# Queries left unnormalised in the delta rule, floors moved to the third level, logarithms joined by a predicated copy, and unread products ahead of three layers

## The chip, the cores and the metric

The kernel runs on the 8 cores of one Trainium2 chip. Two cores share one of four batch rows; there is no traffic between cores. The metric is the device time of the slowest core in microseconds.

## The reference, cut to what matters

Four layers, each `x = x + s * silu(ffn(xn))` with `xn = layernorm(x)` and `s` the layer's mixer of `xn`, on a row of 512 tokens by 256. The change touches layer 0, the head of layer 2 and above all layer 1.

```
# layer 0: state-space mixer
dt = softplus(dt_x @ W_dt.T + b_dt)            # = relu(z) + log(1 + exp(-|z|))
# layer 1: gated delta rule, 16 value heads of 128, 8 key/query heads
q, k = l2_norm(silu(conv(q))), l2_norm(silu(conv(k)))   # t / sqrt(sum(t*t) + 1e-6)
q = q * 128 ** -0.5
per token: S = S * a_t; u = (v_t - k_t S) * b_t; S = S + k_t u; o = q_t S
out = o * rsqrt(mean(o*o) + 1e-6) * w * silu(gate)      # rms norm of each head
# layer 1 ffn: 4-bit weights, unpacked in the kernel, gelu(gate) * up, down
```

The output of a head is linear in q, so a factor on q changes only the weight of the 1e-6 beneath the root of the output's norm.

## The kernel before, in words

Each engine has one instruction queue in program order, and semaphores join the queues; the order of the work is written out by hand per engine. PE is TensorE, DVE is VectorE, ACT is ScalarE, POOL is GpSimd, SP issues most DMAs.

At the head of a layer `norm_rows` (DVE) normalises the four tiles of rows, `turn_rows` (PE, L141) turns them, and `keep_turned` (ACT, L150) keeps them as `xn_fm`, feature by token. An f32 product shows as two records of PE; a transpose as one.

Layer 0 (`mamba_and_experts`): `xp` = W_x xn (L318), dt = W_dt xp (L322), router scores (L325). ACT makes exp(-|z|) (`small`), the logarithm (`logarithm`), DVE a short series for small arguments (`log1p_small`, L73 to L75) and joins the two (`log1p_join`, L80 to L84), for two halves k. Then 32 turns of a loop: ACT `da` (L492), POOL `dbx` (L515), DVE a scan (L617) and `hc` (L582), PE sums them; eight experts run between. The first experts' weights (`e_w`) come by DMA; PE's products for expert 0 (L360) wait for them, the broadcast rows of B (L338, ACT L458) are behind them. The 4-bit weights' first two units are unpacked early (`halve_unit`, `whole_unit`).

Layer 1 (`delta_rule_and_mlp`) runs four groups gi of four heads. A group projects q, k, v (L865), convolves on DVE (`conv`, L1590), and takes silu on ACT. The keys' norms go into rates; the queries are normalised outright: ACT squares (`square`, L1231), PE sums (`squares`, L960), ACT Ln and Exp (L1359, L1362), DVE multiplies (`norm`, L1820), and `norm` comes ahead of the grams that `beside_first(0)` issues. Per tile c of 128 tokens DVE builds L (`build_l`, L1604, L1608) and A (`build_a`, with the floor on G, L1625). POOL clears the triangles (`lower`, `upper`), copies columns (`first_columns`, L1479) and multiplies G by the queries. The triangular matrices are inverted two tiles at a time (pair 0, pair 1), in levels s = 0 to 6: PE transposes and multiplies (L908, L920, L924), DVE masks W (L1639), PE multiplies again (L934), DVE subtracts (L1653). `middle_*` and `beside_*` fill in other work at each level. In pair 1 the states of tiles 0 and 1 are computed (`key_state` L1035, `residue`, `solve`, `read_and_grow`), those of 2 and 3 after it. `value_rates` (L1814) multiplies the rates by the keys' norms. Per tile the output is squared (`read`), summed (`out_norm`, L1075), and gated. The next group's first projections and convolutions stand between the last tiles' work. `take_unit` (DVE), `unpack_unit` (ACT) and `finish_unit` (POOL, L226 to L236) unpack six units of MLP weights for each group.

```
inverse(0, middle_first, beside_first)
inverse(1, middle_second, beside_second)
```

## Time and profile before

| | |
|---|---|
| time before, median of 3 (lowest to highest) | 888.31 us (887.66 to 889.12) |
| the profiled execution's own time | 888.8 us |
| its span on the slowest core (core 6) | 887.1 us |
| spans of all cores | 882.0 to 887.1 us |
| mean granted TensorE clock of the cores | 0.951 to 0.957 |
| layer 0, layer 1, the rest (core 6, about) | 7 to 137, 138 to 639, 639 to 887 us |

The span runs from the first to the last instruction; the profiled execution's own time is 1.7 us more. Rows below are of core 6, and their times count from its first instruction.

### The profile page before, as it was taken

To read this page: it belongs to the slowest core of one execution; us is meant where nothing else is said; L and a number is where in the kernel's file an instruction comes from. 1 tells how busy PE (TensorE), PEld (TensorE's weight loads), DVE (VectorE), ACT (ScalarE), POOL (GpSimd) and SP (SyncE) were. 2 spreads that over 40 slices of the span, in tenths; PEclk is the share of its full clock that TensorE was granted. 3 is DMA by queue.
4 is the path that set the end of the run, shared out by engine and by line. 5 is a ranking of instruction groups with operands and counts; after the bars stand their busy time and mean duration, and the time that the engine had idled before them with its cause. 6 is when DMAs were issued, how large, how long until landed. Compare 5 with 4: busy or idle time off the path is not lost. (4 is left out here: it accounts for less than half of the span.)

```text
span 887.1 us, 12452 instructions; the slowest of 8 cores (882.0 to 887.1 us)
## 1 busy us (share of the span) xinstructions
PE 777.6 (88%) x4067; PEld 587.8 (66%) x4067; DVE 643.5 (73%) x1449; ACT 478.8 (54%) x964; POOL 283.1 (32%) x354
## 2 busy tenths in 40 slices
PE   3779976379899998999989999899698999899998
PEld 1334434256797767977669876698466887667777
DVE  5999987778777986779876698755535666568862
ACT  3766623866458664587645686533333343445551
POOL 0164420547757463555545545400110000000000
PEclk9989996789999999999999999999898999799999
DMA  6100004000100103001020030000199200300000
GB/s 164 61 1 0 1 0 126 25 0 25 72 25 1 48 1 97 25 1 48 1 96 24 1 105 1 0 2 1 29 378 296 110 1 1 107 1 0 1 2 12
DMA packets 17439, 41.99 MB, mean 47 GB/s; under 512 B 7392, under 2 KB 8960, under 8 KB 15328
## 3 DMA queue, kind: packets, MB, share of 16 engines
q1 hardware_dynamic: 15712, 30.86, 11.7%
q0 software_dynamic: 1664, 10.34, 3.3%
q8 instruction: 33, 0.54, 0.2%
q14 instruction: 30, 0.25, 0.1%
HBM read 36.67 MB, written 0.26 MB: 42 GB/s over the span
## 5 line engine op out<-in xcount | busy, mean ns | idle before, releaser
L1590 DVE SCALAR_TENSOR_TENSOR dr_qkv<-bank,dr_cw,dr_qkv 128x511 f32<-128x511 f32 (+2 forms) x96 | 71.2, 746 | 2.0
L1298 ACT ACTIVATE dr_X<-bank 128x256 f32<-128x256 f32 x96 | 35.9, 385 | 52.3 <-PE bank L920 52.1
L934 PEld LDWEIGHTS bank<-dr_W,dr_X 128*128 128x128 f32 x384 | 49.2, 191 | 22.0 <-DVE dr_W L1639 16.4
L865 PE MATMUL bank<-xn_fm,dr_wq 128*128 128x512 f32 x128 | 62.9, 616 | 0.0
L515 POOL TENSOR_TENSOR ma_dbx<-ma_u,ma_b_row 128x512 f32<-128x512 f32 x32 | 43.1, 1352 | 53.2 <-DVE ma_h L617 34.7
L934 PE MATMUL bank<-dr_W,dr_X 128*128 128x128 f32 x384 | 52.0, 278 | 7.9 <-DVE dr_W L1639 7.9
L1479 POOL COPY dr_Lc<-dr_L 128x256 f32<-128x256 f32 x96 | 53.6, 608 | 0.0
L1985 PE MATMUL bank<-e_part,e_w 128*128 128x512 f32 (+1 forms) x200 | 52.7, 407 | 0.4 <-DVE shared L2178 0.4
L334 PE MATMUL bank<-ma_hc,ident 128*128 128x512 f32 x64 | 36.3, 653 | 12.0 <-DVE ma_hc L582 12.0
L617 DVE TENSOR_TENSOR_SCAN ma_h<-ma_da,ma_dbx 128x512 f32<-128x512 f32 x32 | 45.6, 1424 | 1.5 <-POOL ma_dbx L515 0.4
L1653 DVE TENSOR_TENSOR dr_Yb<-dr_Ya,bank 128x256 f32<-128x256 f32 x48 | 20.3, 422 | 32.2 <-PE bank L934 31.7
L1985 PEld LDWEIGHTS bank<-e_part,e_w 128*128 128x128 f32 (+1 forms) x200 | 36.8, 192 | 8.9 <-DVE shared L2178 1.3
L2073 ACT ACTIVATE e_hp<-shared 128x512 fp32r<-128x512 f32 (+1 forms) x25 | 15.8, 633 | 47.6 <-DVE shared L2178 47.6
L1639 DVE TENSOR_TENSOR dr_W<-bank,dr_same 128x256 f32<-128x256 f32 x96 | 37.4, 417 | 4.2 <-PE bank L924 3.1
L2432 POOL MEMSET mla_wv<- 128x512 f32 x1 | 0.5, 526 | 112.0 <-POOLq L49 112.0
L865 PEld LDWEIGHTS bank<-xn_fm,dr_wq 128*128 128x128 f32 x128 | 23.5, 199 | 17.5 <-issue 17.1
L2175 DVE TENSOR_TENSOR shared<-shared,bank 128x512 f32<-128x512 f32 (+1 forms) x25 | 17.2, 688 | 24.4 <-PE bank L1985 23.2
L972 PE MATMUL bank<-xn_fm,nv_wgt 128*128 128x256 f32 x128 | 34.3, 393 | 0.0
L972 PE MATMUL bank<-xn_fm,nv_wup 128*128 128x256 f32 x128 | 34.2, 391 | 0.0
L1450 POOL TENSOR_SCALAR_AFFINE_SELECT dr_L<-dr_L 128x512 f32<-128x512 f32 x16 | 10.6, 663 | 73.7 <-DVE dr_L L1608 73.7
L2011 PE MATMUL bank<-e_w,e_hp 128*128 128x256 f32 (+1 forms) x200 | 32.0, 304 | 1.0 <-DVE e_hp L2127 1.0
L1085 PE MATMUL bank<-dr_wo,dr_o 128*128 128x256 f32 x128 | 30.7, 383 | 2.3 <-DVE dr_o L1748 1.2
(404 smaller groups left out, 2218.1 us busy)
## 6 DMA issues: line engine op xcount, KB each, us to landing
e_w<-in_e_w POOLq DMA_DIRECT2D x4, 1328.0 KB, 18.8
dr_wq<-in_dr_wq SPq DMA_DIRECT2D x4, 1024.0 KB, 5.7
e_w<-in_e_w POOLq DMA_DIRECT2D x1, 2560.0 KB, 27.1
e_w<-in_e_w SPq DMA_DIRECT2D x1, 2048.0 KB, 13.8
dr_wg<-in_dr_wg SPq DMA_DIRECT2D x4, 512.0 KB, 6.6
dr_wo<-in_dr_wo SPq DMA_DIRECT2D x4, 512.0 KB, 4.3
mla_wo<-in_mla_wo SPq DMA_DIRECT2D x1, 2048.0 KB, 11.6
mla_wqn<-in_mla_wqn SPq DMA_DIRECT2D x1, 1536.0 KB, 7.2
```

What stands on the lines that cost most here:

```text
L334: pe.matmul(y_ps[k][:], ident[:], hc[:, i % 4, :], start=(n == 0), stop=(n == NS - 1)).then_inc(sig["y_used"], 1)
L515: pool.tensor_tensor(dbx[:, i % 4, :], u[:, k, :], b_row[:, n % 3, :], ALU.mult).then_inc(sig["dbx"], 1)
L617: dve.tensor_tensor_scan(h[:, i % 2, :], da[:, i % DA, :], dbx[:, i % 4, :], 0.0, ALU.mult, ALU.add).then_inc(sig["h"], 1)
L865: last = pe.matmul(ps[TILE[i]][:], wq[:, k, i * P:(i + 1) * P], xn_fm[:, k, :], start=(k == 0), stop=(k == K2 - 1))
L934: last = pe.matmul(ps[WB[j]][:, HW + q * P:HW + (q + 1) * P], X[:, j, q, :], W[:, j, of_pair(q)], start=True, stop=True)
L972: last = pe.matmul(ps[MLP][:, n * HS:(n + 1) * HS], w_[:, gi % 2, k, f * P:(f + 1) * P], xn_fm[:, k, z_ * HS:(z_ + 1) * HS], start=(k == 0 ...
L1298: act.activation(X[:, j].rearrange("p q n -> p (q n)"), ps[XB[j]][:, 0:HW], ACT.Copy).then_inc(sig["xt"], 1)
L1479: pool.tensor_copy(Lc[:, j, s - 1, :].rearrange("p (h n b) -> p h n b", h=HG, n=1 << s), L[:, c].rearrange("p h (b two n) -> p h two n b", ...
L1590: ins = dve.scalar_tensor_tensor(out=qkv[:, i, n:], in0=ps[TILE[i]][:, 0:S - n], scalar=cw[:, i, 3 - n:4 - n], in1=qkv[:, i, n:], op0=ALU. ...
L1639: dve.tensor_tensor(blocks(W[:, j]), blocks(ps[WB[j]][:, 0:HW]), bc(same[s - 1][:], 2, 1 << s), ALU.mult).then_inc(sig["w"], 1)
L1985: last = pe.matmul(ps[2 * (u % 2) + n][0:rows(u), :], l, r, start=(i == 0), stop=(i == len(terms) - 1))
L2011: last = pe.matmul(half_bank(4, t), part_, w2[0:rows(u), u, :], start=(u == 0 and t % 2 == 0 and n == 0), stop=(u == NU - 1 and n == 1), s ...
```

## The change

- **Queries.** `squares`, the queries' `square`, Ln and Exp, and `norm` go. G is multiplied by unnormalised queries. ACT squares both query tiles at once, scaled by 128 times the root of 1e-6 (`query_squares`, level 1 of pair 1, in place), and DVE adds them to each tile's squared output (`with_query`, new, 16 in all) ahead of `out_norm`, which waits for `osum`; the constant under that root becomes 128 * 1e-12.
- **Order in layer 1.** The floors on G of tiles 0 to 2 move from the ends of `build_a` to the middle of level 3. `value_rates` moves from level 6 to level 1. The memset of the state moves from DVE to POOL behind `first_columns(0)`. `key_state(0)` waits for three value tiles, the fourth is waited for by `query_state(0)`. In group 0 the conv and silu of the queries come ahead of `rows_of_sums` and of the decays, `decay_rows` follow the grams, the first halves are written first, `finish_unit` 2 starts after the column sums, 3 between `upper` and `lower(2)`, 4 and 5 behind `first_columns(1)`; units 4 and 5 are taken at levels 2 and 4 and unpacked at 3 and 5.
- **Layer 0.** W_x is loaded first and on its own semaphore, the first codes from ACT's queue; `keep_turned` stands ahead of ACT's wait for the loads; half of the scores stand ahead of dt. `log1p_join`'s five operations on a half become three, the last a `copy_predicated` by a mask that ACT makes (`choice`); ACT takes over 1 + e (`sums`) and the second half's first step (`series_begin`). `join(1)` stands ahead of `hidden(0)`.
- **Unread products.** `stay_busy` issues n products of `ones` and `ident` that nothing reads: 11 ahead of and 5 behind layer 0's transposes, 14 and 5 in layers 1 and 2, and 26 ahead of group 0's inverse.

```
+def stay_busy(pe, g, n, bank=7):
+    for i in range(n):
+        pe.matmul(g["ps"][bank][:, 0:P], g["ones"][:], g["ident"][:], start=True, stop=True)
+def turn_rows(pe, g, ahead=0, behind=0):
     sig = g["ln_sig"]
+    stay_busy(pe, g, ahead)
     for t in range(NT):
         pe.wait_ge(sig["xn"], t + 1)
         for k in range(K2):
             last = pe.transpose(g["ps"][k][:, t * P:(t + 1) * P], g["s"][:, t, k::2], g["ident"][:])
     last.then_inc(sig["turned"], 1)
+    stay_busy(pe, g, behind)
...
-        pairs = [late[0], (wx[:], d["ma_wx"]), (wdt[:], d["ma_wdt"]), (bdt[:], d["ma_bdt"]), (na[:], d["ma_alog"]), (dp[:], d["ma_d"])]
+        pairs = [(wdt[:], d["ma_wdt"]), late[0], (bdt[:], d["ma_bdt"]), (na[:], d["ma_alog"]), (dp[:], d["ma_d"])]
...
-                load_codes(sp, packed, d, 0)
+                sp.dma_start(wx[:], d["ma_wx"]).then_inc(sig["wx_in"], 16)
...
-                turn_rows(pe, g)
-                pe.wait_ge(sig["load"], 16 * len(pairs))
+                turn_rows(pe, g, 11, 5)
+                pe.wait_ge(sig["wx_in"], 16)
...
+                pe.wait_ge(sig["load"], 16 * len(pairs))
+                scores((0, 1))
...
+                scores((2, 3)).then_inc(ex["lg"], 1)
...
+                load_codes(act, packed, d, 0)
                 norm_deviation(act, g, norm, g["ln_sig"])
                 act.preload_act_table_set("natural_log_exp_and_others")
+                keep_turned(act, g)
                 act.wait_ge(sig["load"], 16 * len(pairs))
                 act.activation(na[:], na[:], ACT.Exp).then_inc(sig["na"], 1)
                 act.wait_ge(sig["na"], 1)
                 act.mul(na[:], na[:], -1.0).then_inc(sig["na"], 1)
-                keep_turned(act, g)
-                for unit in range(EARLY_UNITS):
-                    halve_unit(act, packed, unit)
+                halve_unit(act, packed, 0)
...
+                halve_unit(act, packed, 1)
...
+                def sums(k):
+                    act.wait_ge(sig["ez"], k + 1)
+                    act.activation(wz[:, k, :], az[:, k, :], ACT.Copy, bias=1.0).then_inc(sig["w"], 1)
+                def series_begin(k):
+                    act.activation(dt[:, k, :], az[:, k, :], ACT.Copy, scale=-0.25, bias=1.0 / 3.0).then_inc(sig["tail"], 1)
+                def choice(k):
+                    if k == 0:
+                        act.wait_ge(ex["set"], 5)
+                    act.activation(mask[:, k, :], az[:, k, :], ACT.Relu, bias=least[:, 0:1]).then_inc(sig["mask"], 1)
...
-                    dve.tensor_scalar(wz[:, k, :], az[:, k, :], 1.0, None, ALU.add).then_inc(sig["w"], 1)
-                    dve.wait_ge(sig["w"], k + 1)
-                    log1p_small(dve, st, az[:, k, :], dt[:, k, :])
+                    e, series = az[:, k, :], dt[:, k, :]
+                    if k == 0:
+                        dve.wait_ge(sig["ez"], 1)
+                        st.link(dve.tensor_scalar(series, e, -0.25, 1.0 / 3.0, ALU.mult, ALU.add))
+                    else:
+                        dve.wait_ge(sig["tail"], 1)
+                    st.link(dve.tensor_tensor(series, series, e, ALU.mult))
+                    for c in (-0.5, 1.0):
+                        st.link(dve.scalar_tensor_tensor(out=series, in0=series, scalar=c, in1=e, op0=ALU.add, op1=ALU.mult))
                 def join(k):
                     dve.wait_ge(sig["lz"], k + 1)
-                    log1p_join(dve, st, az[:, k, :], wz[:, k, :], lz[:, k, :], dt[:, k, :])
+                    e, w_, ln_w, series = (t[:, k, :] for t in (az, wz, lz, dt))
+                    st.link(dve.scalar_tensor_tensor(out=w_, in0=w_, scalar=1.0, in1=e, op0=ALU.subtract, op1=ALU.subtract))
+                    st.link(dve.tensor_tensor(w_, ln_w, w_, ALU.subtract))
+                    dve.wait_ge(sig["mask"], k + 1)
+                    st.link(dve.copy_predicated(series, mask[:, k, :].bitcast(mybir.dt.int32), w_))
...
                 join(0)
+                join(1)
                 hidden(0)
-                join(1)
...
-                    def squares(i):
-                        pe.wait_ge(sig["sq"], at("sq", i - KG + 1))
-                        pe.matmul(ps[TILE[i]][:], ones[:], sq[:, i % 2, :], start=True, stop=True).then_inc(sig["ss"], 1)
...
+                            pe.wait_ge(sig["vt"], at("vt", CH - 1))
                         for h in range(KG):
                             last = pe.matmul(ps[KS][:, 2 * h * P:2 * (h + 1) * P], qkv[:, h, c * P:(c + 1) * P], flat(state[:, 2 * h:2 * h + 2, :]),
                                              start=True, stop=True)
...
                     def query_state(c):
                         pe.wait_ge(sig["qg"], at("qg", c + 1))
-                        if c >= 1:
+                        if c == 0:
+                            pe.wait_ge(sig["vt"], at("vt", CH))
...
-                        pe.wait_ge(sig["osq"], at("osq", c + 1))
+                        pe.wait_ge(sig["osum"], at("osum", c + 1))
...
                     k_tok(1)
-                    if gi == 0:
+                    if gi:
+                        mlp_down(gi - 1, 1)
+                    gram(0, False).then_inc(sig["kk_ps"], 1)
+                    pe.wait_ge(sig["kt"], at("kt", 1))
+                    gram(1, False).then_inc(sig["kk_ps"], 1)
+                    if gi:
+                        mlp_down(gi - 1, 2)
+                    else:
                         pe.wait_ge(pre["crow"], 1)
                         decay_rows(0, 0)
                         decay_rows(0, 1)
-                    if gi:
-                        mlp_down(gi - 1, 1)
-                    gram(0, False).then_inc(sig["kk_ps"], 1)
-                    squares(2)
-                    pe.wait_ge(sig["kt"], at("kt", 1))
-                    gram(1, False).then_inc(sig["kk_ps"], 1)
-                    squares(3)
-                    if gi:
-                        mlp_down(gi - 1, 2)
+                        stay_busy(pe, g, 26, 2)
...
+                    def query_squares():
+                        act.wait_ge(sig["qg"], at("qg", CH))
+                        act.wait_ge(sig["kk_ps"], at("kk_ps", CH))
+                        both = qkv[:, KG:QK, :].rearrange("p k n -> p (k n)")
+                        act.activation(both, both, ACT.Square, scale=P * EPS ** 0.5).then_inc(sig["qq"], 1)
...
+                        first_halves()
                         gates_and_rates()
                         act.wait_ge(sig["cw_in"], 16)
                         tap(0)
...
                         decay_of_start()
                         tap(1)
                         tap(2)
+                        silu(0)
                         tap(3)
+                        silu(1)
...
+                    if gi:
+                        silu(2)
+                    key_square(0)
+                    key_square(1)
+                    if gi == 0:
+                        silu(2)
+                    silu(3)
+                    k_tok(0)
+                    k_tok(1)
+                    act.preload_act_table_set("natural_log_exp_and_others")
+                    if gi == 0:
                         decays(0, 0)
                         decays(0, 1)
-                        silu(2)
-                        silu(3)
-                        square(2)
-                        square(3)
-                        first_halves()
-                    else:
-                        silu(2)
-                        key_square(0)
-                        key_square(1)
-                        silu(3)
-                        square(2)
-                        k_tok(0)
-                        square(3)
-                        k_tok(1)
-                    act.preload_act_table_set("natural_log_exp_and_others")
-                    for i in range(KG, QK):
-                        act.wait_ge(sig["ss"], at("ss", i - KG + 1))
-                        st.mark(act.activation(ps[TILE[i]][:], ps[TILE[i]][:], ACT.Ln, bias=eps[:, 0:1]))
-                    st.wait()
-                    for i in range(KG, QK):
-                        act.activation(ps[TILE[i]][:], ps[TILE[i]][:], ACT.Exp, scale=-0.5, bias=qb[:, 0:1]).then_inc(sig["rn"], 1)
                     key_norms()
...
-                        if gi == 0 and 1 <= s <= NU - NEXT:
-                            unpack_unit(act, packed, 0, NEXT + s - 1)
+                        if gi == 0 and s in (3, 5):
+                            unpack_unit(act, packed, 0, NEXT + s // 2 - 1)
...
+                        if s == 1:
+                            query_squares()
...
-                pool.wait_ge(pre["crow"], 1)
-                for u in range(EARLY_UNITS, NEXT):
-                    finish_unit(pool, packed, 0, u)
+                pool.wait_ge(pre["cum"], 1)
+                finish_unit(pool, packed, 0, EARLY_UNITS)
...
+                    if gi:
+                        pool.wait_ge(sig["qs"], at("qs", 0))
+                        pool.wait_ge(sig["s"], at("s", 0))
+                    pool.memset(state[:], 0.0).then_inc(sig["s"], 1)
                     upper(0)
                     upper(1)
...
+                    if gi == 0:
+                        finish_unit(pool, packed, 0, EARLY_UNITS + 1)
...
+                    first_columns(1)
                     if gi == 0:
                         for u in range(NEXT, NU):
                             finish_unit(pool, packed, 0, u)
-                    first_columns(1)
...
-                    dve.memset(state[:], 0.0).then_inc(sig["s"], 1)
...
+                    def floors(c):
                         dve.tensor_scalar(flat(G[:, c]), flat(G[:, c]), LEAST, None, ALU.max).then_inc(sig["g"], 1)
...
+                            value_rates()
...
+                            floors(3)
...
-                        if s == 6:
-                            value_rates()
+                        if s == 3:
+                            for c in range(CH - 1):
+                                floors(c)
...
+                    def with_query(c):
+                        dve.wait_ge(sig["osq"], at("osq", c + 1))
+                        dve.wait_ge(sig["qq"], at("qq", 1))
+                        four = osq[:, c % 2, :].rearrange("p (k two n) -> p k two n", k=KG, two=2)
+                        dve.tensor_tensor(four, four, bc(qkv[:, KG:QK, c * P:(c + 1) * P], 2, 2), ALU.add).then_inc(sig["osum"], 1)
...
+                        conv(2)
+                        conv(3)
                         rows_of_sums()
                         decay_of_start()
-                        conv(2)
-                        conv(3)
...
-                    norm(2)
-                    norm(3)
...
+                    with_query(3)
+                    gate(3)
...
-                turn_rows(pe, g)
+                turn_rows(pe, g, 14, 5)
```

## Rows read from the trace of the kernel before

**Rows 1.** Page, part 1 (busy time, share, instructions) and one group of part 5.
```profile
PE 777.6 (88%) x4067; PEld 587.8 (66%) x4067; DVE 643.5 (73%) x1449; ACT 478.8 (54%) x964; POOL 283.1 (32%) x354
...
L865 PE MATMUL bank<-xn_fm,dr_wq 128*128 128x512 f32 x128 | 62.9, 616 | 0.0
```
**Rows 2.** Waits of PE, 290 to 403 us (group 1): total, times, longest.
```profile
PE bank L908 <- DVE dr_Y L1653: 2.4, 1, 2.4
PE bank L1035 <- DVE dr_vtok L1703: 1.5, 1, 1.5
```
**Rows 3.** Timeline of layer 0's head: start, us, instruction, [idle before <- releaser].
```profile
14.69 3.70 PE L318 MATMUL bank<-xn_fm,ma_wx 128*96 128x512 f32 x4 [2.14 <-ACT xn_fm L150]
...
23.48 2.98 DVE L75 SCALAR_TENSOR_TENSOR ma_dt<-ma_dt,ma_az 128x512 f32<-128x512 f32 x3
...
28.12 3.75 PE L360 MATMUL bank<-xn_fm,e_w 128*128 128x512 f32 x4 [1.76 <-DMA e_w<-in_e_w]
...
34.12 0.69 DVE L82 TENSOR_TENSOR ma_wz<-ma_wz,ma_dt 128x512 f32<-128x512 f32 x1
...
34.37 0.60 ACT L458 ACTIVATE ma_b_row<-bank 128x512 f32<-128x512 f32 x1 [2.75 <-PE bank L338]
...
43.34 1.95 ACT L492 ACTIVATE ma_da<-ma_dt,ma_na 128x512 f32<-128x512 f32 x3 [0.73 <-DVE ma_dt L571]
...
46.33 2.21 DVE L617 TENSOR_TENSOR_SCAN ma_h<-ma_da,ma_dbx 128x512 f32<-128x512 f32 x1 [0.40 <-POOL ma_dbx L515]
```
**Rows 4.** Timeline of layer 1's head and of group 0 as far as level 1.
```profile
144.83 3.60 PE L843 MATMUL bank<-nv_acc,xn_fm 128*128 128x32 f32 x16 [1.55 <-ACT xn_fm L150]
...
174.88 2.07 PE L960 MATMUL bank<-dr_sq,ones 128*128 128x512 f32 x2 [8.57 <-ACT dr_sq L1231]
...
177.91 0.75 DVE L1604 SCALAR_TENSOR_TENSOR dr_L<-dr_A,bank 128x256 f32<-128x256 f32 x2 [4.55 <-PE bank L892]
...
189.51 1.16 PE L934 MATMUL bank<-dr_W,dr_X 128*128 128x128 f32 x8 [1.85 <-DVE dr_W L1639]
```
**Rows 5.** Windows: us, busy PE, PEld, DVE, ACT, POOL, PEclk, DMA, GB/s.
```profile
144.80:148.20 3.40, 3.37 (x16) 3.40 (x17) 2.11 (x7) 0.00 (x0) 0.00 (x0) 0.50 0.80 159
338.00:340.00 2.00, 2.00 (x6) 1.55 (x6) 1.06 (x3) 0.89 (x1) 0.00 (x0) 0.50 0.94 363
```
**Rows 6.** Timeline: L934 at level 2 of group 0, then at levels 1 and 2 of group 1.
```profile
195.79 1.33 PE L934 MATMUL bank<-dr_W,dr_X 128*128 128x128 f32 x8 [2.30 <-DVE dr_W L1639]
...
306.97 1.16 PE L934 MATMUL bank<-dr_W,dr_X 128*128 128x128 f32 x8 [0.99 <-DVE dr_W L1639]
...
310.70 1.11 PE L934 MATMUL bank<-dr_W,dr_X 128*128 128x128 f32 x8
```
**Rows 7.** Timeline of the hand-over from pair 0 to pair 1, groups 0, 1 and 3.
```profile
218.54 1.05 PE L934 MATMUL bank<-dr_W,dr_X 128*128 128x128 f32 x8
...
229.86 1.05 PE L934 MATMUL bank<-dr_W,dr_X 128*128 128x128 f32 x8
...
331.41 2.50 DVE L1814 TENSOR_TENSOR dr_be_all<-dr_be_all,dr_kr 128x16 f32<-128x16 f32 x1
...
332.59 1.05 PE L934 MATMUL bank<-dr_W,dr_X 128*128 128x128 f32 x8
...
345.20 1.05 PE L934 MATMUL bank<-dr_W,dr_X 128*128 128x128 f32 x8
...
563.25 1.05 PE L934 MATMUL bank<-dr_W,dr_X 128*128 128x128 f32 x8
...
574.19 1.05 PE L934 MATMUL bank<-dr_W,dr_X 128*128 128x128 f32 x8
```
**Rows 8.** Durations by line: ns min/median/max, then first and last start.
```profile
L1712 DVE TENSOR_TENSOR dr_kd<-dr_ktok,dr_dcol x12: 681/775/1530, 234.6 to 611.1; 128x512 f32<-128x512 f32 x12
```
**Rows 9.** Timeline of layer 2's head.
```profile
640.50 1.98 PE L141 MATMUL bank<-ident,s_mix 128*128 128x128 f32 x8 [6.46 <-DVE s_mix L126]
...
643.75 5.38 PE L2020 MATMUL bank<-xn_fm,shared 128*128 128x512 f32 x8 [1.27 <-ACT xn_fm L150]
```

79 lines of the change are left out of this document (39 added, 40 removed).

## The prediction

> **What bounds the kernel now.** The page comes first [rows 1]: PE is busy for 88% of the span, DVE for 73%, and no other engine comes near. A busy PE is not yet a bound, so the waits of PE over one whole group of layer 1 come next [rows 2]: they add to little over 5 us in 115, the two largest shown being 2.4 us at the hand-over from pair 0 to pair 1 and 1.5 us for the values. A group is thus PE's queue in program order; what shortens it is a product less, a wait less, or a stretch less at half clock. The timelines of the heads are read last [rows 3, 4, 9], because there PE waits long, and slow durations stand beside the waits. PE has two levels, 2.4 and 1.2 GHz. At half clock a record of 512 columns takes 3.70/4, so about 0.85 us back to back, and at full clock half of that (a whole record, its drain with it, has a mean of 0.62 us [rows 1, 3]); sixteen records of 32 columns take 3.60 us, 0.225 each, at a granted clock of 0.50 [rows 4, 5]. In layer 0's head the granted clock reads 1.00 while the durations are the slow ones; I go by the durations.
>
> The sum is made against the profiled execution's 888.8 us; it lies 0.5 us over the median of 888.3, which I take off at the end.
>
> **Layer 0.** W_x no longer waits for all loads and `keep_turned` no longer for the last small one, so the product that starts at 14.69 can start about 1 us sooner. That does not set the end: DVE is busy from unpacking until its loop. There `small` loses one operation of 0.43 us on each half and one of 0.43 us on the second, and `join` two of five, at 0.69 to 0.75 us each [rows 3]. The new `copy_predicated` is in no row: from below the 0.42 us of a one-input operation, from above the 0.75 us of one with two inputs; I take 0.7, being nearest to it in operands, and keep 4 x 0.1 us. DVE saves 1.3 + 2.8 us and reaches the loop some 5 us earlier. What is late next is ACT: the row of B at 34.37 stands behind the products of expert 0, which wait for their weights until 28.12; behind that row come four loads of function tables and two silus ahead of the second `da` at 43.34, which waited only 0.73 us for DVE [rows 3]. The weights are issued two DMAs sooner (0.9 us), so the second `da` comes at 42.4, and the second scan right behind it instead of at 46.33: **-3.8 us**, bounds -1.5 (the weights land no earlier and ACT's five added operations of 0.6 us get in the way) and -5. The loop behind it is DVE's and keeps the gain. Nothing is charged for the 11 and 5 unread products (16 x 0.45 = 7.2 us at most), since PE waits for the rows until 10.5 and its product's new start is not what DVE waits for, nor for the first codes' two issues on ACT, which hold its first table load by under 1 us in a wait.
>
> **Layer 1, head and group 0.** The 16 small records of L843 at full clock save half of their 3.60 us, 1.5 us net of a little delay. The larger thing is PE's wait of 8.57 us for the queries' squares, behind which the second gram stands; DVE waits 4.55 us for that gram, and the first L934 starts at 189.51 [rows 4]. With the squares gone, `build_l(1)` comes behind the decays at about 169.4 instead of 177.91. Against this stand the 26 unread products, two records each: 0.225 us a record at half clock, about 0.11 at full, so 5.8 us if PE is fast, 11.7 if slow throughout. I put their start, behind `decay_rows`, at 165.2; PE has had little to do by then, and I take half of the way between the two prices and less, 7.8 us, so they end at 173, 1.5 us after the triangles are ready. Two tiles' transposes, four tiles' grams, level 1's transposes and first products, the decay rows and a projection are some 6.4 us of PE at full clock, so level 1's L934 comes at 179.4: **-10.1 us**, bounds -7 and -12. At level 2 group 0 takes 195.79 - 189.51 = 6.28 us where group 1 takes 3.73 [rows 4, 6], since ACT unpacks a unit ahead of the decays; that unit moves to level 3: **-2.1 us** after 0.4 us for its new place. At level 5 it delays a gate that PE waits for: **+1.5 us**. The hand-over to pair 1 takes 11.32 us (218.54 to 229.86) [rows 7]; with `first_columns(1)` ahead of two unpacked units and without `value_rates` I take 8.5: **-2.8 us**.
>
> **Hand-over, groups 1 to 3.** It takes 12.61 us in group 1 (332.59 to 345.20) and 10.94 in group 3 (563.25 to 574.19); group 2 is like group 1 [rows 7]. In all three, `value_rates`, an operation on 16 elements, takes 2.50 us while POOL copies columns, the convolution behind it and the next Y are late, and PE waits 2.4 us for Y [rows 2, 7]. In groups 1 and 2 PE then falls to half clock, 0.50 at 338 [rows 5], which is the 1.7 us between the two kinds. Without the wait I take 8.5 us for each: -4.1 - 4.1 - 2.4 = **-10.6 us**; bounds -7 (the wait goes, the slow stretches stay) and -12. At level 1 `value_rates` costs 0.2 us or one collision; +0.6 us in three groups.
>
> **Heads of groups 1 to 3.** The norm takes two operations of 0.68 us off DVE, the memset 0.48, the floors 0.6 each ahead of level 1's W, for which PE waits 0.99 us [rows 6]; PE loses two products of 0.86 us, 1.7 us in all, of which the chain DVE-POOL-PE gives back part. I take -2.05 us each, **-6.2 us**. The three floors come back in the middle of level 3, 1.3 us, into a wait of 0.5 us and a slack of 1.1 us; so nothing is gained or lost there. If that cover is gone it is +0.8 us a group. POOL's memset of 0.5 us lies in its wait for A.
>
> **Values.** `key_state(0)` no longer waits for the fourth value tile (1.5 us [rows 2]), but `query_state(0)` does, 0.86 us behind it: -0.75 us in four groups, **-3.0 us**.
>
> **The added squares.** `query_squares`, an ACT operation of 1,024 elements, about 1.1 us, lies in ACT's idle 2.5 us of level 1. The 16 adds of `with_query` lie nearest to L1712, two inputs from SBUF, 0.68 to 1.53 us [rows 8]. For tile 1 the add lies in a wait. For tile 0 I take +0.2 us (four times), for tile 2 +0.35 (three times). For tile 3 it stands ahead of `gate(3)` and two convolutions, and the last product waits for the sum behind them: +1.4 us at three transitions (0.7 alone, 2.0 if POOL is met twice). Together **+6.1 us**, bounds +2 and +12.
>
> **A rule on this.** L1814 takes 2.50 us for 16 elements while POOL copies, and L1712 goes up to 1.53 us [rows 7, 8]. The Trainium skill (SBUF — State Buffer, Who interferes with whom) says that a VectorE operation with both inputs in SBUF and a GpSimd operation that reads SBUF exclude each other for the whole instruction; by that rule `with_query` could each time wait for a POOL operation, and the sum would be that of the second rival below. The trace agrees that such a delay exists.
>
> **Layer 2.** Here the unread products speak against the change. PE enters the layer at about 639, and its transposes started at 640.50 [rows 9]. 14 unread products take 6.3 us at half clock; I take 5.5 us, as PE turns fast within them, so the transposes start at 644.4, four us later. They then take 1 us instead of 1.98, and L2020 3.5 us instead of 5.38 [rows 9]; the end of L2020 moves by **+1.2 us**, bounds 0 and +3.
>
> **Sum.** -3.8 - 10.1 - 2.1 + 1.5 - 2.8 - 10.6 + 0.6 - 6.2 - 3.0 + 6.1 + 1.2 = -29.2 us. 888.8 - 29.2 = 859.6; less 0.5, **859.1 us**. Its own range from the bounds, which will not all fall on one side, is 852 to 866.
>
> **Rivals.**
> First, the groups keep their length. DVE is 73% busy [rows 1], and what it loses at the head it may want again at levels 2 to 4; the hand-over then keeps its waits for another reason. Of the 10.6 and 6.2 us half goes, and the 1.1 us of slack too: +8.4 + 3 x 0.8 = +10.8, **870 us**. For it: W at level 1 is already awaited [rows 6]. Against: the 2.50 us operation is plainly seen ahead of the wait [rows 7]. Chance 0.17.
> Second, every add meets POOL and lies on the path: 16 x 1.53 = 24.5 us instead of 6.1, **877.5 us**. For it: [rows 8]; against: the median is 0.775, and POOL idles in much of pair 1. Chance 0.06.
> Third, the unread products never raise the clock. Then 26 of them take 11.7 instead of 7.7 us, the half clock of rows 4 stays (1.5), layer 2 loses 3 more and 1.9 on L2020: +10.4, **869.5 us**. For it: PE stayed at 0.50 through the whole of L843's run [rows 4, 5]. Against: after the slow stretch at 338 it was fast again for L934 at 345.20, 1.05 us for eight [rows 5, 7]. Chance 0.08.
> Fourth, on the other side: the adds are priced like L1814, 2.50 us each [rows 7]. 40 us on the path instead of 6.1 makes **893 us**. From 2.3 us an add ((29.2 + 6.1)/16 = 2.2) the kernel is slower. Against: L1814 meets an unbroken chain of copies, the adds do not. Chance 0.02.
> Fifth, more is gained: adds hidden (-4), the triangles not held up by the unread products (-1.5), layer 0 at its bound (-1.2) and hand-overs at theirs: **851 us**. Chance 0.12.
> The forecast has the remaining 0.55.
>
> **Range and chances.** 850 to 873 us leaves out some 0.17. What a measurement of this kernel tells from no change is about 0.2%, 1.8 us. All cases but the fourth are faster; with something for what I have not seen: faster 0.95, same 0.02, slower 0.03.
>
> **What would show it.** L934 at level 1 of group 0 about 10 us earlier (with layer 0's 3.8 on top); the hand-overs near 8.5 us, L1814's successor at 0.2 us, no half clock there; no L1820, L960, L1359; the last L1085 of a group later against its `gate(3)`; the transposes of layer 2 about 4 us behind the layer's start and L2020 in 3.5 us. I am wrong if the unread products end after the triangles by more than 2 us, if `with_query` averages over 1 us, or if PE finds another wait at levels 3 and 4.

## The result, and the profile after

The changed kernel takes 863.2 us (863.0, 863.2, 863.6), the kernel before 888.0 (four: 886.7 to 889.1). The ratio is 0.9722, interval 0.9703 to 0.9741: 24.8 us faster. The forecast was 859.1, its own range 852 to 866, the wide one 850 to 873.

The page's part 1, the slowest core, and the projection's group, as in [rows 1]:
```profile
PE 776.3 (90%) x4211; PEld 594.4 (69%) x4211; DVE 636.9 (74%) x1447; ACT 469.6 (55%) x947; POOL 284.5 (33%) x358
...
L917 PE MATMUL bank<-xn_fm,dr_wq 128*128 128x512 f32 x128 | 62.4, 612 | 0.0
```
PE is as busy as before, in a span 26 us shorter; what went are its waits. A core differs from another by up to 4.4 us, so I measure stages from start to start of the same products (L986 after, L934 before) in every core of the profiled execution and take the median over cores. In a fourth execution (920.9 us), and in most of the experiments', some cores ran at a lower clock and took longer; only cores with a granted clock above 0.96 are counted there.

| stage, us | before | after | change | forecast |
|---|---|---|---|---|
| start to the last scan of layer 0 | 127.1 | 122.6 | -4.5 | -3.8 |
| from there to level 1 of group 0 | 60.1 | 49.1 | -11.0 | -10.1 |
| group 0, level 1 to 2 | 6.28 | 6.22 | -0.1 | -2.1 |
| group 0, level 2 to 3 | 5.26 | 5.91 | +0.6 | 0 |
| group 0, level 3 to 6 | 17.0 | 18.8 | +1.8 | +1.5 |
| hand-over, group 0 | 11.32 | 10.51 | -0.8 | -2.8 |
| hand-overs, groups 1 to 3 (mean of 24 before) | 3 x 11.91 | 3 x 8.70 | -9.6 | -10.6 |
| pair 1, level 1 to 2 (values), four groups | 4 x 7.48 | 6.72, 3 x 6.62 | -3.3 | -3.0 |
| pair 1's last level to the next level 1, three times | 3 x 48.5 | 3 x 49.0 | +1.4 | -6.2 and +6.1 less what lies in groups |
| group 3's last level to layer 3's transposes | 160.5 | 160.5 | 0.0 | +1.2 |

Layer 0's head, after, core 1, against [rows 3] (start, us, instruction, idle before it):
```profile
12.85 1.88 PE L328 MATMUL bank<-xn_fm,ma_wx 128*96 128x512 f32 x4
...
26.36 3.75 PE L377 MATMUL bank<-xn_fm,e_w 128*128 128x512 f32 x4 [7.90 <-DMA e_w<-in_e_w]
...
31.48 0.74 DVE L618 COPY_PREDICATED ma_dt<-ma_mask,ma_wz 128x512 f32<-128x512 int32 x1
...
41.45 1.35 DVE L666 TENSOR_TENSOR_SCAN ma_h<-ma_da,ma_dbx 128x512 f32<-128x512 f32 x1
```
W_x is done in 1.88 us instead of 3.70, and the copy costs 0.74 where I took 0.7. The products of expert 0, which wait for their weights, start 1.8 us sooner in this core than in core 6 before; but over the eight cores their start varies by about 2 us, and the median goes from 26.5 to 26.1 only, 0.5 us sooner where I took 0.9.

Layer 1's head, against [rows 4]:
```profile
140.90 1.94 PE L895 MATMUL bank<-nv_acc,xn_fm 128*128 128x32 f32 x16 [2.00 <-ACT xn_fm L159]
...
160.24 7.65 PE L139 MATMUL bank<-ident,ones 128*128 128x128 f32 x52
...
166.53 0.63 POOL L1487 TENSOR_SCALAR_AFFINE_SELECT dr_L<-dr_L 128x512 f32<-128x512 f32 x1 [1.40 <-DVE dr_L L1650]
...
167.72 1.04 PE L960 MATMUL bank<-ident,dr_L 128*128 128x128 f32 x8
...
173.98 1.16 PE L986 MATMUL bank<-dr_W,dr_X 128*128 128x128 f32 x8
```
Windows of the same core, columns as in [rows 5]: across L895, then over the first and the later part of the unread products:
```profile
140.90:142.80 1.90, 1.90 (x17) 1.90 (x18) 0.00 (x0) 0.94 (x2) 0.00 (x0) 1.00 0.58 70
160.24:163.50 3.26, 3.26 (x19) 3.26 (x17) 2.75 (x8) 3.25 (x11) 0.00 (x0) 0.53 0.00 0
163.50:167.70 4.20, 4.20 (x38) 4.20 (x37) 2.51 (x11) 1.66 (x6) 1.81 (x4) 0.96 0.02 4
```
The 52 records took 7.65 us (forecast 7.8), nearly all of the first 3.3 us at 1.2 GHz; L895 runs at 2.4 GHz, in 1.94 us instead of 3.60. The triangle of tile 1 is ready at 167.16 (166.53 + 0.63), and the products on the triangles start at 167.72, when the unread products are through: they are held up by 0.56 us in this core, by 0.1 to 1.3 us over the eight.

The hand-over of group 1, against [rows 7], and PE's waits in the group, against [rows 2] (in all, times, longest):
```profile
318.54 1.05 PE L986 MATMUL bank<-dr_W,dr_X 128*128 128x128 f32 x8
...
327.24 1.05 PE L986 MATMUL bank<-dr_W,dr_X 128*128 128x128 f32 x8
```
```profile
PE bank L1124 <- DVE dr_osq L1798: 1.5, 1, 1.5
PE bank L960 <- POOL dr_L L1487: 1.0, 1, 1.0
PE bank L1134 <- DVE s_mix L1814: 0.9, 1, 0.9
PE bank L1094 <- DVE dr_vtok L1752: 0.7, 1, 0.7
PE bank L960 <- DVE dr_Y L1698: 0.2, 1, 0.2
```
The waits for Y (2.4) and for the values (1.5) are now 0.2 and 0.7; the longest left is the one for the added squares, which the change brought.

Group 0, level 1 to 2, the stage that gave nothing (against [rows 6]), then its hand-over:
```profile
176.13 1.27 POOL L238 TENSOR_TENSOR nv_wup<-nv_wup,shared 128x512 f32<-128x512 f32 x1
176.15 0.61 PE L976 MATMUL bank<-dr_Yb,dr_Lc 128*128 128x128 f32 x4
176.29 3.82 DVE L1650 TENSOR_SCALAR dr_L<-dr_L,dr_br 128x128 f32<-128x128 f32 x4
...
180.71 1.94 PE L986 MATMUL bank<-dr_W,dr_X 128*128 128x128 f32 x8 [2.84 <-DVE dr_W L1684]
...
207.86 3.10 DVE L1692 TENSOR_TENSOR dr_Ya<-ident,dr_W 128x256 f32<-128x256 f32 x2
```
DVE's scaling of tile 2's triangle lasts 3.82 us beside the unit that POOL now finishes here; elsewhere the same four operations take 0.88. PE waits 2.84 us behind it. Before the change it was ACT that was late at this place: its unit runs from 189.16 to 191.02, the decays stand behind it, and DVE waits for them (core 6, before):
```profile
189.16 0.72 ACT L215 ACTIVATE shared<-nv_m 128x512 f32<-128x512 int32 x1 [2.86 <-DVE nv_sg L206]
...
193.07 0.75 DVE L1604 SCALAR_TENSOR_TENSOR dr_L<-dr_A,bank 128x256 f32<-128x256 f32 x2 [1.94 <-ACT dr_A L1270]
```
At the hand-over after the change the two operations of Y take 3.10 us beside POOL's next unit; in group 1, with POOL idle, 1.14.

### The profile page after: what moved, and what is told of

Read it like the earlier page. It is cut to its first block and busy times, and to the rows that moved or that the text cites. A ratio compares the mean times of both kernels' runs of the same rounds, so it can differ in the third digit from the quotient of the medians.

```text
span 861.3 us, 12743 instructions; the slowest of 8 cores (856.9 to 861.3 us)
## 1 busy us (share of the span) xinstructions
PE 776.3 (90%) x4211; PEld 594.4 (69%) x4211; DVE 636.9 (74%) x1447; ACT 469.6 (55%) x947; POOL 284.5 (33%) x358
## 5 line engine op out<-in xcount | busy, mean ns | idle before, releaser
L1348 ACT ACTIVATE dr_X<-bank 128x256 f32<-128x256 f32 x96 | 36.1, 385 | 58.4 <-PE bank L972 58.2
L986 PEld LDWEIGHTS bank<-dr_W,dr_X 128*128 128x128 f32 x384 | 49.4, 194 | 20.2 <-DVE dr_W L1684 15.4
L554 POOL TENSOR_TENSOR ma_dbx<-ma_u,ma_b_row 128x512 f32<-128x512 f32 x32 | 43.6, 1368 | 49.1 <-DVE ma_h L666 34.7
L986 PE MATMUL bank<-dr_W,dr_X 128*128 128x128 f32 x384 | 53.4, 283 | 4.7 <-DVE dr_W L1684 4.5
L1516 POOL COPY dr_Lc<-dr_L 128x256 f32<-128x256 f32 x96 | 51.8, 594 | 0.0
L351 PE MATMUL bank<-ma_hc,ident 128*128 128x512 f32 x64 | 35.4, 639 | 10.4 <-DVE ma_hc L631 10.4
L139 PE MATMUL bank<-ident,ones 128*128 128x128 f32 x160 | 26.4, 340 | 14.4 <-PEq L49 14.4
L139 PEld LDWEIGHTS bank<-ident,ones 128*128 128x128 f32 x160 | 25.6, 254 | 14.9 <-issue 14.9
L2228 DVE TENSOR_TENSOR shared<-shared,bank 128x512 f32<-128x512 f32 (+1 forms) x25 | 17.2, 688 | 23.7 <-PE bank L2038 22.5
L1487 POOL TENSOR_SCALAR_AFFINE_SELECT dr_L<-dr_L 128x512 f32<-128x512 f32 x16 | 10.1, 634 | 72.1 <-DVE dr_L L1650 72.1
```

The source lines that it names most:

```text
L139: pe.matmul(g["ps"][bank][:, 0:P], g["ones"][:], g["ident"][:], start=True, stop=True)
L351: pe.matmul(y_ps[k][:], ident[:], hc[:, i % 4, :], start=(n == 0), stop=(n == NS - 1)).then_inc(sig["y_used"], 1)
L554: pool.tensor_tensor(dbx[:, i % 4, :], u[:, k, :], b_row[:, n % 3, :], ALU.mult).then_inc(sig["dbx"], 1)
L986: last = pe.matmul(ps[WB[j]][:, HW + q * P:HW + (q + 1) * P], X[:, j, q, :], W[:, j, of_pair(q)], start=True, stop=True)
L1348: act.activation(X[:, j].rearrange("p q n -> p (q n)"), ps[XB[j]][:, 0:HW], ACT.Copy).then_inc(sig["xt"], 1)
L1516: pool.tensor_copy(Lc[:, j, s - 1, :].rearrange("p (h n b) -> p h n b", h=HG, n=1 << s), L[:, c].rearrange("p h (b two n) -> p h two n b", ...
```

## Experiments

All are the changed kernel with one edit or with those of two runs together. "Cores" is the median span, over all executions, of the cores counted as said above (26 to 50 spans each); the changed kernel has 858.4. The times of stages are medians over such cores of the profiled execution, with the changed kernel's in brackets.

**1. POOL's unit 3 behind tile 2's mask.**
```diff
                     upper(1)
-                    if gi == 0:
-                        finish_unit(pool, packed, 0, EARLY_UNITS + 1)
                     lower(2)
                     upper(2)
+                    if gi == 0:
+                        finish_unit(pool, packed, 0, EARLY_UNITS + 1)
```


> The changed kernel with one move: in group 0 POOL finishes the MLP's unit 3 behind the mask of tile 2 instead of ahead of it. After the change, level 1 to level 2 of group 0 took 5.9 to 6.7 us where group 1 takes 3.8, and DVE's scaling of the triangle of tile 2 (four operations of 128 elements) lay 3.82 us long at 176.29 beside POOL's unit, against 0.88 us elsewhere. Theory A (the two exclude each other, and this took the place of ACT's unit, which the change had moved away): those four operations are back at 0.9 us, level 2 starts 2 to 2.9 us earlier, and POOL does the unit in its 6 us of waiting at 184.8 to 190.9; the time falls by 2 to 3 us, to about 861. Rival B (level 2 waits for something else, the exponentials of tile 2 on ACT or the products of PE): the four operations are short, level 2 starts where it did, the time is the same within 0.5 us. Rival C (the unit only moves its collision to the operations of level 3): level 2 is 2 to 3 us earlier and level 4 is not.

Level 1 to 2: 3.75 us (6.22). Level 2 to 3: 7.24 (5.91); 3 to 6: 20.3 (18.8). Cores 859.5. POOL's unit beside DVE's scaling was the cause of level 2's delay, and the collision moved, as rival C says. Core 1, level 2:
```profile
177.81 1.26 POOL L238 TENSOR_TENSOR nv_wup<-nv_wup,shared 128x512 f32<-128x512 f32 x1
177.94 1.41 DVE L214 TENSOR_SCALAR nv_m<-nv_code 128x512 int32<-128x512 int32 x1
179.15 1.32 POOL L240 TENSOR_TENSOR nv_wup<-nv_wup,shared 128x512 f32<-128x512 f32 x1
179.28 1.48 DVE L215 TENSOR_SCALAR nv_sg<-nv_code 128x512 int32<-128x512 int32 x1
...
181.14 1.16 PE L986 MATMUL bank<-dr_W,dr_X 128*128 128x128 f32 x8 [2.64 <-DVE dr_W L1684]
181.34 2.58 DVE L1670 TENSOR_SCALAR dr_G<-dr_G 128x512 f32<-128x512 f32 x3
```
Operations with one input, 0.42 us when alone, last about as long as POOL's product beside them and end with it or just behind it; the three floors (L1670) take 2.58 us instead of 1.09.

**2. As 1, and POOL waits ahead of units 4 and 5.**
```diff
                     if gi == 0:
+                        pool.wait_ge(sig["xy"], at("xy", NQ + 2))
                         for u in range(NEXT, NU):
```


> The kernel of the run before this one, and POOL waits for level 0 of the second pair before it finishes units 4 and 5 of group 0. In the changed kernel the first Y of the second pair (two operations with both inputs in SBUF) took 3.10 us at 207.86 while POOL worked at unit 4; in groups 1 to 3, where POOL is idle there, 1.14 to 1.25 us, and the hand-over takes 8.7 us against 10.5 to 10.9 in group 0. Theory A: the two operations take 1.2 us, the hand-over of group 0 falls to 8.7 to 9 us, 2 us come off on top of the run before, to about 859. Rival B (the later end of the units is paid elsewhere: POOL is busy with the next group's units all through pair 1, and DVE's and ACT's steps of those units wait for it): the hand-over is shorter by 2 us but the second pair is longer by 1 us or more, and the gain is under 1 us.

The two operations of Y take 1.15 us, as theory A says, but the hand-over is 12.55 us (10.51) and not shorter, and the next level of pair 1 takes 7.6 us (6.7); cores 862.2. DVE's take of the next group's first unit, ahead of W, waits 3.28 us for unit 4. Neither theory: it is rival B's mechanism, but more than the whole gain is paid back.

**3. ACT's gate ahead of its unit at level 5.**
```diff
                         elif s == 5:
+                            if gi == 0:
+                                gate(1)
+                                unpack_unit(act, packed, 0, NEXT + 1)
+                                silu(5)
+                            else:
+                                silu(5)
+                                gate(1)
```


> The changed kernel with ACT's order at level 5 of group 0 turned: the gate of tile 1 first, then the unpacked unit, then the silu. My forecast put +1.5 us on the unit at level 5, because it delays a gate that PE waits for; levels 3 to 6 of group 0 did take 1.8 us longer than before. Theory A (the gate is what PE waits for): PE's waits of 0.9 and 1.5 us for the gates go, level 6 starts 1.2 to 1.8 us earlier, 1.5 us off the time. Rival B (any 2 us of ACT at this level are late somewhere: the gate of tile 2 or the transposed blocks come late instead): under 0.5 us.

Levels 3 to 6: 17.2 us (18.8); hand-over 10.8 (10.5). Cores 857.3. Theory A: PE's waits for the gates are gone, and 0.3 of the 1.6 us is lost again at the hand-over. Of the forecast 1.5 us the cores show 1.1.

**4. Layer 2 without unread products** (`turn_rows(pe, g)` there).

> The changed kernel without the 14 and 5 unread products of layer 2. My forecast put +1.2 us on them (bounds 0 and +3): transposes 4 us later, the projection at full clock. In the changed kernel the transposes do start about 3.8 us later against the end of layer 1, take 1.0 us instead of 2.0, and the projection 3.67 us instead of 5.38. Theory A: without them the transposes start 4 us earlier and are slow again, and the end of the projection comes 0.5 to 1.5 us earlier: 1 us off the time. Rival B (what PE gains by its faster clock equals what it waits): no change within 0.5 us. Rival C (the clock stays low into the products behind the projection): 1 us slower.

Layer 2's head with them, then without (core 1 in both):
```profile
618.71 1.11 PE L149 MATMUL bank<-ident,s_mix 128*128 128x128 f32 x8
619.66 1.28 PE L139 MATMUL bank<-ident,ones 128*128 128x128 f32 x10
621.09 3.67 PE L2073 MATMUL bank<-xn_fm,shared 128*128 128x512 f32 x8
```
```profile
611.37 1.99 PE L149 MATMUL bank<-ident,s_mix 128*128 128x128 f32 x8 [6.44 <-DVE s_mix L126]
614.62 5.47 PE L2073 MATMUL bank<-xn_fm,shared 128*128 128x512 f32 x8 [1.27 <-ACT xn_fm L159]
```
Without them the transposes start 3.8 us earlier, counted from the end of layer 1, but take 0.9 us more, and from their end to layer 3's transposes it takes 120.8 us against 117.9. Cores 858.1: rival B, the two cancel.

**5. POOL's unit 3 back in the head.**
```diff
-                finish_unit(pool, packed, 0, EARLY_UNITS)
+                for u in range(EARLY_UNITS, NEXT):
+                    finish_unit(pool, packed, 0, u)
...
                     upper(1)
-                    if gi == 0:
-                        finish_unit(pool, packed, 0, EARLY_UNITS + 1)
                     lower(2)
```


> The changed kernel with POOL's unit 3 of group 0 back where it was before the change, in the head behind unit 2. In the run that moved it behind the mask of tile 2, level 1 to 2 fell from 6.2 to 3.75 us, but DVE's take of the next unit (0.41 us each) took 1.41 and 1.48 beside it and the three floors 2.58 instead of 1.09, and levels 2 to 6 became 2.8 us longer: nothing was left. In the head POOL idles for 10 us ahead of the first mask. Theory A (it is the place beside the loop's narrow operations that costs): level 1 to 2 takes 3.8 us, levels 2 to 6 take 24.7 as in the changed kernel, the head to level 1 is up by at most 0.5 us for the row sums and small products that the unit meets there; 2 to 2.4 us off, about 861. Rival B (the head is as tight: the sums of the keys and the triangles come late): the head is 1.5 us or more longer, the time the same.

Level 1 to 2: 3.69; 2 to 3: 5.18; 3 to 6 as it was. But from layer 1's transposes to level 1 it is 37.5 us (35.9), and from the last scan of layer 0 51.6 (49.1), cores 858.2: the levels are as in theory A, the head and the time as in rival B. The head's reason (core 5):
```profile
156.67 1.26 POOL L241 TENSOR_TENSOR shared<-shared 128x512 f32<-128x512 f32 x1
156.79 1.30 DVE L1600 CAST dr_crow_part<-nv_hid 32x256 bf16<-32x256 f32 x1
...
158.08 1.26 POOL L245 TENSOR_TENSOR nv_wup<-nv_wup,shared 128x512 f32<-128x512 f32 x1
158.12 1.50 DVE L1601 TENSOR_TENSOR nv_hid<-nv_hid,dr_crow_part 32x256 f32<-32x256 f32 x1
```
Two operations in the chain to the decay rows take 2.80 us instead of 0.69 (0.28 and 0.41).

**6. As 5, and unit 4 ahead of the decayed queries.**
```diff
                     upper(3)
+                    if gi == 0:
+                        finish_unit(pool, packed, 0, NEXT)
                     decayed_queries((0, 1))
```


> The kernel of the run before this one, with POOL's unit 4 of group 0 ahead of the decayed queries instead of behind the copies of columns, so that at the hand-over DVE's first Y of pair 1 meets copies of 0.5 us instead of products of 1.3 us. Theory A (each operation of DVE waits for the end of the one that POOL has in hand): the two operations take about 2 us instead of 3.10, the hand-over 9.4 us instead of 10.5, 1 us more off than the run before. Rival B (the copies are what the first products of pair 1 wait for, and they end 6 us later): the hand-over is as long or longer, by up to 2 us, and nothing is gained.

Hand-over 10.97 (10.51), levels 3 to 6 20.7 (18.8); cores 861.5. The number is rival B's, the mechanism is neither's. The take of unit 5 costs 2.6 us instead of 1.1, and the two operations of Y take 3.11 us (core 4):
```profile
200.76 6.22 POOL L1517 COPY dr_Lc<-dr_L 128x256 f32<-128x256 f32 x12
206.32 3.11 DVE L1692 TENSOR_TENSOR dr_Ya<-ident,dr_W 128x256 f32<-128x256 f32 x2
...
206.93 0.61 POOL L235 CAST nv_wdn<-nv_m 128x512 f32<-128x512 int32 x1
...
207.62 1.41 POOL L238 TENSOR_TENSOR nv_wdn<-nv_wdn,shared 128x512 f32<-128x512 f32 x1
```
Y meets only the last copies, which end at 206.98; the cast and the first product of unit 5 follow, and the second operation of Y ends at 209.43, behind that product.

**7. The rates of the values back at level 6.**
```diff
                             build_l(2)
-                            value_rates()
...
                         elif s == 6:
+                            value_rates()
                             conv(7, taps=(1, 2))
```


> The changed kernel with one part undone: the values' rates (one operation on 16 elements) back in the middle of level 6. My forecast put the whole of the hand-overs' gain, 10.6 us in groups 1 to 3 and 2.8 in group 0, on this operation and the half clock that its wait brings, less 0.6 us at level 1. Theory A: the hand-overs are 12.6, 12.6 and 10.9 us again (8.70 in the changed kernel), the operation takes 2.5 us beside POOL's copies, the time rises by 8 to 11 us, to about 873. Rival B (in the changed kernel POOL is earlier, since the queries are decayed without the norm and the columns are copied in time): the operation is short, at most 0.5 us each, and the time rises by 1 to 2 us.

Core 0, group 1:
```profile
314.06 2.63 DVE L1872 TENSOR_TENSOR dr_be_all<-dr_be_all,dr_kr 128x16 f32<-128x16 f32 x1
314.58 2.09 POOL L1516 COPY dr_Lc<-dr_L 128x256 f32<-128x256 f32 x5
315.24 1.05 PE L986 MATMUL bank<-dr_W,dr_X 128*128 128x128 f32 x8
318.86 1.55 PE L960 MATMUL bank<-ident,dr_L 128*128 128x128 f32 x8 [2.57 <-DVE dr_Y L1698]
...
327.98 1.05 PE L986 MATMUL bank<-dr_W,dr_X 128*128 128x128 f32 x8
```
The operation on 16 elements ends at 316.69, with the last of POOL's copies (316.67). Hand-overs of groups 1 to 3 are near 11.05 or near 12.75 us and nothing between, that of group 0 is 12.5 (10.5); cores 870.8, +12.4 us, and the three quickest executions took 877.7 to 878.8. Theory A in its mechanism, and more than its 8 to 11 us. The clock behind the same wait, in two cores:
```profile
326.00:328.00 2.00, 2.00 (x15) 1.85 (x14) 2.00 (x5) 1.38 (x2) 0.00 (x0) 1.00 0.96 383
```
```profile
322.00:324.00 2.00, 2.00 (x9) 1.82 (x8) 1.57 (x4) 1.54 (x2) 0.00 (x0) 0.50 1.09 297
```
Each is the stretch of 2 us right behind the wait: the first in core 1, with a hand-over of 11.05, the second in core 5, with 12.72. The wait is 2.56 us in both, and only one of them falls to 1.2 GHz.

**8. Without the added squares.**
```diff
-                    with_query(3)
...
-                        pe.wait_ge(sig["osum"], at("osum", c + 1))
+                        pe.wait_ge(sig["osq"], at("osq", c + 1))
```
All four calls of `with_query` are gone.

> The changed kernel without the 16 additions of the queries' squares: the output's norm then lacks its small term. It prices them. My forecast took +6.1 us for them (bounds +2 and +12), of it 1.4 us for tile 3 at three transitions and 1.05 us for tile 2. Theory A: 6 us less, about 857; each transition from the last level of pair 1 to the next group's level 1, 48.9 us in the changed kernel, is 1.8 us shorter. Rival B (they lie in waits of DVE while PE is the bound): 1 to 2 us less. Rival C (each waits for POOL): 15 us or more less.

Cores 851.7, -6.7 us; the execution 856.6 instead of 863.2. The transitions take 46.7, 47.0 and 46.9 us, 2.1 us less each; 0.2 more goes inside pair 1 of each of groups 0 to 2, 0.4 behind group 3. Theory A.

**9. Experiments 3 and 5 together.**

> Two of the runs before together: POOL's unit 3 of group 0 in the head, and ACT's gate ahead of its unit at level 5. Alone they gave -1.6 us (levels 1 to 3 3.2 us shorter, head 1.6 longer, since POOL's products met two small operations of DVE on which the decay rows wait) and -1.3 (levels 3 to 6 1.6 shorter, hand-over 0.3 longer). Theory A: they add, -2.9 us, about 860.5. Rival B (level 5's gain came out of a wait that the earlier levels now have): -1.6 alone.

Levels 1 to 6 gain what both gained, 4.8 us; cores 857.5, -0.9, quickest executions 861.6 and 863.7. From the transposes to level 1 it is 38.7 us (37.5 in experiment 5), but that is a matter of where one begins to count. The transposes start 13.1 us behind the last scan of layer 0 in some cores and 14.2 in others, and where they start late level 1 is hardly later; the median is over different shares of the two. From the last scan to level 1 it is 51.8 us here, 51.6 in experiment 5 and 51.7 in 6, which have the same head. So the two edits do add; but alone they gave -1.1 and -0.2 us by the cores, and not the -1.3 and -1.6 from which both theories start.

**10. As 9, with unit 3 in two parts.**
```diff
                 finish_unit(pool, packed, 0, EARLY_UNITS)
+                finish_unit(pool, packed, 0, EARLY_UNITS + 1, end=False)
...
                     lower(2)
+                    if gi == 0:
+                        finish_unit(pool, packed, 0, EARLY_UNITS + 1, begin=False)
                     upper(2)
```
The first part is the cast and two sums, the last part two products; the unit's old place, ahead of `lower(2)`, is empty.

> As the run before it, but POOL ends unit 3 in two parts: the first three operations in the head, the last two (1.3 us each) behind the mask of tile 2's triangle, where it waits for 2 us. Theory A (the head was late by the two small operations that POOL's last two products met): the head is 1.6 us shorter again, level 1 to 2 keeps its 3.7 us, and levels 2 to 3 lose at most 1 us of that; -3.5 to -4.5 us against the changed kernel, about 859.5. Rival B (the last two meet the take of unit 4 or the narrow operations at level 2 for 1.3 us each and delay the mask): no better than the run before it, or up to 1 us slower.

Transposes to level 1: 36.1 (from the last scan 49.35); level 1 to 2 3.7; 2 to 3 6.3; 3 to 6 17.25. Cores 855.5, executions 860.0 and 860.4: 3 us faster than the changed kernel, the best version. Theory A in its mechanism; its gain of 3.5 to 4.5 us is a little too high. Core 1, the two operations of experiment 5 with POOL done in time, and tile 2's triangle:
```profile
153.88 0.28 DVE L1610 CAST dr_crow_part<-nv_hid 32x256 bf16<-32x256 f32 x1
154.19 0.41 DVE L1611 TENSOR_TENSOR nv_hid<-nv_hid,dr_crow_part 32x256 f32<-32x256 f32 x1
...
171.96 0.88 DVE L1659 TENSOR_SCALAR dr_L<-dr_L,dr_br 128x128 f32<-128x128 f32 x4
```

**11. Without the 26 unread products of group 0.**

> The changed kernel without the 26 and 2 unread products ahead of group 0. In the changed kernel they run from 160.2 to 167.7 us (52 records in 7.65 us, half of them at half clock), and the triangles' products start at once behind them. My forecast gave 7.8 us for them and 1.5 us by which they end behind the triangles. Theory A (they hold the triangles up by a little, and buy a full clock for the products behind them, some 6.4 us of work): without them these start up to 0.5 us earlier, at half clock, and level 1 comes 1 to 3 us later: 1 to 3 us slower. Rival B (the clock rises within the first products in any case, or the chain is DVE's): the same within 0.5 us, or 0.5 faster.

There are 26 of them, 52 records: the 2 in `stay_busy(pe, g, 26, 2)`, which the expectation counts as products, is the bank that they write. Transposes to level 1: 36.5 us (35.9), from the last scan 50.05 (49.1). Cores 859.4, quickest execution 862.9. Between the two theories. Core 0:
```profile
162.83 1.11 PE L960 MATMUL bank<-ident,dr_L 128*128 128x128 f32 x4 [0.91 <-POOL dr_L L1486]
163.74 3.33 PE L944 MATMUL bank<-dr_qkv 128*128 128x128 f32 x16
```
The grams take 3.33 us in this core instead of 1.95, but the triangles' products start as soon as each triangle is ready, where the unread products hold them up by 0.1 to 1.3 us. From the triangle of tile 1 to level 1 it takes 7.7 us instead of 6.7 (medians). The full clock is thus worth more than the 0.9 us that is left, and part of it is spent on waiting for the unread products to end; a smaller number of them was not tried.

**12. Layer 0's part undone.**

> The changed kernel with the whole of layer 0's part undone (loads, unread products, both logarithms, the copy under a predicate). My forecast: 3.8 us for this part, bounds 1.5 and 5, kept by the loop of DVE behind it. In the traces the second scan starts 4.0 us earlier than before and the last 4.4. Theory A: the time rises by 4 us, to about 867.5, and the second scan starts at 45.5. Rival B (layer 1's head hides part of it, since its weights and constants arrive at their own time): the scans are 4 us later, the level 1 of group 0 only 2 to 3.

Second scan at 45.4 us (41.5), last scan at 127.2 (122.6); cores 864.1, +5.7; executions 867.3 and 869.1. Theory A; layer 1's head takes what it took (49.1 us), so nothing is given back. The cores lose 1.1 us more than the scans do, and where is not known. The weights do not set the second scan here: the products of expert 0 start at 25.7 in the median, no later than in the changed kernel.

## Why the prediction was right, and where it was not

The direction held, and so did the mechanisms of the large terms, except that of layer 0 in part; the forecast came out 4.1 us too low, and one place makes up more than that.

- **Group 0's inside is the step that failed.** The forecast has -2.1 us at level 2, "since ACT unpacks a unit ahead of the decays; that unit moves to level 3", and -2.8 at the hand-over, "with `first_columns(1)` ahead of two unpacked units and without `value_rates`". Together with +1.5 that is -3.4, and it measured +1.5 (-0.1, +0.6, +1.8, -0.8). ACT's unit did delay level 2 before, by the wait of 1.94 us shown above (no run moves it alone); but the same change moved POOL's half of unit 3 from the head into level 1, and POOL's units 4 and 5 stayed beside the first Y of pair 1, which costs 2.0 us there. I had followed the queues of ACT and DVE past the moved work, and not POOL's. Experiments 1, 5 and 10 show it for level 2: the scaling back at 0.88 us, level 1 to 2 at 3.7, where the forecast amounts to 4.2. For the hand-over experiment 2 brings Y back to 1.15 us, but pays for it elsewhere.
- **The +1.5 at level 5** was right in size and place; experiment 3 takes it away by order alone.
- **Layer 0, -3.8:** -4.5 in the traces, of it -4.0 at the second scan, and 4.1 to 5.8 by experiment 12. That the size came out is in part luck. My sum moved the second `da` by 0.9 us, for the weights, and put the scan right behind it. In the median over cores the second `da` comes 2.0 us sooner (42.5 to 40.5), and the scan 1.0 us behind it, where it was 3.0. Before, it waited for DVE's `ma_dt` in seven of eight cores, up to 1.05 us; the 0.73 us of core 6 stands in [rows 3], and my sum left it out. Now it waits in no core and stands behind ACT's own queue, as I had said of what is late next. The weights have about 0.5 us of the 2.0.
- **Layer 1's head, -10.1:** -11.0. The unread products end 0.1 to 1.3 us behind the triangle of tile 1 where I took 1.5, and hold its products up by that. Without them the cores are 1.0 us slower. The third rival is out because the clock does rise; its 10.4 us is not tested, as experiment 11 takes the products away instead of leaving them slow. What the squares, the order of the work and the unread products ahead of the transposes give, each by itself, no run shows.
- **Hand-overs, -10.6:** -9.6. I took one core's pattern, slow in groups 1 and 2 and not in 3, for the rule; over eight cores before, 14 of 24 hand-overs were near 12.6 us and 10 near 10.9, and all 24 after are 8.70. Undoing the one line gives +12.4 over four groups, 10.5 of it in groups 1 to 3.
- **Heads, -6.2, and adds, +6.1:** 6.6 to 7.3 for the adds, by experiment 8. Tile 3's cost as foreseen, 1.75 us for the operation beside POOL and 1.5 of it in a wait of PE; 16 of them have a mean of 0.97 us, just under the 1 us from which I would have been wrong, and the second rival (every add meets POOL) is out: 10 of 16 take 0.68. The heads then gave 3 x (48.5 - 46.9), 4.8 us and not 6.2, as a difference; no run undoes them.
- **Values, -3.0:** -3.3 in the traces, with no run of its own. **Rates at level 1, +0.6:** +0.05 each; the operation takes 0.17 us there. In group 0 it meets POOL in four of eight cores, for 1.23 us.
- **Layer 2, +1.2:** 0.0 by experiment 4. The transposes start 3.8 us later, and by the scores behind the projection 2.7 of it have come back, so at the point that I forecast it is +1.1. Further on 0.6 come back at the experts' first products and 0.6 just ahead of layer 3's transposes; why was not tried, and my sum had nothing there.

**The rule, once more.** In the prediction the Trainium skill (SBUF — State Buffer, Who interferes with whom) was used for operations with two inputs alone. The same section says that copies, casts and `tensor_scalar` can enter a mode with both ports, in which they and GpSimd shut each other out. Experiments 1 and 5 agree: a `tensor_scalar` goes from 0.42 to 1.41 us, a cast from 0.28 to 1.30, each about as long as POOL's product beside it.

## To carry over

When a change moves work between engines, list what every engine does beside the narrow operations of the loop before and after: here POOL's unit of 6 us, moved by the change and missing from my sum, ate the 2.5 us that ACT's had given. The wait falls on whoever is on the path, so POOL's work belongs beside DVE operations that read PSUM, which did not lengthen here, and splitting it at its own operations (experiment 10) can be worth more than moving it whole. Keeping PE busy while it waits is worth what the products right behind it would lose on the critical path, less what they wait for it: 1.0 us in experiment 11 and nothing in experiment 4. And count a stage from an event that the edit cannot move, or by two of them: the same head was 37.5 or 38.7 us long from the transposes, and 51.6 to 51.8 from the last scan.

## What the runs showed of the hardware

- A one-input DVE operation of 32 x 256 elements takes 0.28 us alone and 1.30 beside a POOL product; a two-input operation with one input in PSUM (the mask of W, 128 x 256 elements) takes 0.40 to 0.43 us in the changed kernel's trace, beside POOL as without it.
- Short copies on POOL, back to back, hold a two-input operation of DVE not for one copy (0.4 to 0.6 us) but to the end of their row: the rates' 16 elements take 2.63 us in experiment 7 and 2.50 before the change, and end with the last copy.
- The same program, with the same wait of 2.56 us, falls to 1.2 GHz in some cores and not in others: hand-overs near 11.05 or near 12.75 us, with nothing between, in one execution.
- `copy_predicated` on 128 x 512 elements: 0.73 to 0.74 us.
